# Spreading the 4-bit weight scales with TensorE instead of through DRAM, and making both nibbles in one ScalarE pass

### Which function is being tuned?

```python
# x: (2, 512, 1024); ctx: (2, 1024, 1024); hidden 2752; GROUP 64
x = x + fake_quant(layernorm(x)) @ fake_quant(ctx)
def dequant_q40(w, s, out_features, in_features):   # one int32 holds one packed byte
    msb = w >> 4
    lsb = (w & 15 ^ 8) - 8
    g = jnp.concatenate([msb, lsb], axis=1).reshape(-1, GROUP)
    return (g * s[:, None]).reshape(out_features, in_features)
y = layernorm(x)
h = silu(y @ W1.T) * (y @ W3.T)          # W1, W3: 2752 x 1024
x = x + h @ W2.T                         # W2: 1024 x 2752
```

### What does the change do?

The DRAM store and the broadcast reads of the scales are gone. Each unit's scales lie in a stripe of 32 partitions; TensorE multiplies a stripe by a 0/1 matrix (`picks`), which puts every scale on the partitions that need it, into two PSUM banks (one for each nibble); ScalarE copies both banks into `s_bc`, with the nibbles interleaved. This is done for each unit and piece: 80 more matmuls and 40 more copies. One ScalarE pass multiplies the packed int32 by 4096 into int32; read as two int16, its halves are the low and the high nibble. VectorE's shift is gone; it multiplies the interleaved cells, one instruction for each piece (two for the first four units), and the matmuls read the weights with a step of two elements. The low piece of h moves from GpSimd to VectorE, the refinement of 1/std and its two products move from GpSimd to ScalarE, and the low parts of the scales to VectorE. `raw` has 4 slots in place of 3 and `s_bc` 4 in place of 5, up accumulators use 3 banks in place of 4, and the first three turns of h share one bank. The scale load is half as large and comes after the fourth part of ctx, and x brings the four quantization scalars with it.

```diff
+STRIPE = 32
+IN_STRIPE = 4
+IN_BLOCK = 2 * IN_STRIPE
+S_BLOCKS = -(-NU // IN_BLOCK)
+S_ROWS = [P, P, P // 2]
+MATRICES = 3
+PICKS = 2 * IN_STRIPE
...
-RAW_SLOTS = 3
+RAW_SLOTS = 4
 NIB_SLOTS = 3
 W_SLOTS = 4
-S_SLOTS = 5
-NIB_LEAD = 3
+S_SLOTS = 4
...
+HOSTED = {0: [2], 1: [3], 2: [4, 5]} | {u: [u + 3] for u in range(3, NU - 3)}
+AFTER_PART = {(0, 0): [(0, 1), (1, 1)], (0, 1): [(2, 0)], (0, 2): [(2, 1)], (2, 0): [(4, 0)], (2, 1): [(4, 1)],
+              (2, 2): [(5, 0), (5, 1)]}
+AFTER_PART |= {(u, p): [(HOSTED[u][0], p)] for u in HOSTED if u not in (0, 2) for p in range(PIECES)}
+LATE_SPREAD = 15
...
+def spread_banks(v, piece):
+    if v < FIRST_SPREADS:
+        return ((6, 7), (2, 3))[v]
+    if v < LATE_SPREAD:
+        return ((6, 7), (4, 5))[piece]
+    return ((0, 1), (2, 3))[piece]
...
-        wdq = sb("wdq", [P, W_SLOTS, PIECES, NIBS, UP_CHI * BANK], F16)
-        s_bc = sb("s_bc", [P, S_SLOTS, NIBS, PIECES * BANK], F16)
+        wdq = sb("wdq", [P, W_SLOTS, PIECES, UP_CHI * BANK, NIBS], F16)
+        s_bc = sb("s_bc", [P, S_SLOTS, PIECES, BANK, NIBS], F16)
         raw = sb("raw", [P, RAW_SLOTS, UP_CHI * BANK], I32)
-        nibs = sb("nibs", [P, NIB_SLOTS, NIBS, UP_CHI * BANK], I16)
-        x2 = sb("x2", [P, D], F32)
+        nibs = sb("nibs", [P, NIB_SLOTS, UP_CHI * BANK], I32)
...
-            def spread(u):
-                b = scale_slot(u)[1]
-                sp.wait_ge(s_stored[b], 16)
-                if u >= S_SLOTS:
-                    sp.wait_ge(weighed, weighed_to(u - S_SLOTS, 1, 1))
-                quad, b = scale_slot(u)
-                r0 = scale_row(quad, u % 2 if u < UP_UNITS else DOWN[u - UP_UNITS][1])
-                src = s_store[b:b + 1, r0:r0 + S_STEP * (S_ROWS - 1) + 1:S_STEP, :].rearrange("b p n -> p b n")
-                sp.dma_start(s_bc[:, u % S_SLOTS, :, :].rearrange("p j n -> p (j n)"),
-                             src.to_broadcast([S_ROWS, S_COPIES, NIBS * PIECES * BANK])
-                             ).then_inc(s_spread[u % S_SLOTS], 16)
...
-            for ch in range(NC_):
-                pool.wait_ge(h_hi, ch + 2)
-                for (low, whole), (high, _) in zip(h_cells(1, ch), h_cells(0, ch)):
-                    nc.gpsimd.tensor_tensor(low, whole, high, ALU.subtract).then_inc(h_lo, 1)
...
-            def take_apart(u):
...
+            def shift(u):
                 act.wait_ge(raw_in[u % RAW_SLOTS], 32 * (u // RAW_SLOTS + 1))
-                src = raw[:, u % RAW_SLOTS, 0:flat(u)]
                 if u >= NIB_SLOTS:
-                    act.wait_ge(weighed, weighed_to(u - NIB_SLOTS, 0, 1))
-                nc.scalar.activation(nibs[:, u % NIB_SLOTS, 0, 0:flat(u)], src, ACT.Copy, scale=1.0 / 16,
-                                     bias=-7.5 / 16).then_inc(high_ok, 1)
-                if u >= NIB_SLOTS:
-                    act.wait_ge(weighed, weighed_to(u - NIB_SLOTS, 1, 1))
-                nc.scalar.copy(nibs[:, u % NIB_SLOTS, 1, 0:flat(u)], src).then_inc(cast_ok, 1)
+                    act.wait_ge(weighed, weighed_to(u - NIB_SLOTS, 1))
+                nc.scalar.activation(nibs[:, u % NIB_SLOTS, 0:flat(u)], raw[:, u % RAW_SLOTS, 0:flat(u)], ACT.Copy,
+                                     scale=float(2 ** LOW_SHIFT)).then_inc(nib_ok, 1)
+            def hold_scales(v, piece):
+                n = UNITS[v][1]
+                b0, b1 = spread_banks(v, piece)
+                act.wait_ge(spread_ok, spread_no(v, piece) + 1)
+                if v >= S_SLOTS:
+                    act.wait_ge(weighed, weighed_to(v - S_SLOTS, piece))
+                dst = s_bc[:, v % S_SLOTS, piece, 0:n, :]
+                dst = (dst if piece else dst.bitcast(BF16)).rearrange("p n j -> p j n")
+                nc.scalar.copy(dst, ps[:, b0:b1 + 1, 0:n]).then_inc(held_ok, 1)
...
+            link(nc.scalar.activation(l(TMP), l(RSTD), ACT.Copy, scale=l(VAR)))
+            link(nc.scalar.activation(l(TMP), l(TMP), ACT.Copy, scale=l(RSTD)))
+            link(nc.scalar.activation(l(TMP), l(TMP), ACT.Copy, scale=-0.5, bias=1.5))
+            link(nc.scalar.activation(l(RSTD), l(RSTD), ACT.Copy, scale=l(TMP)))
+            nc.scalar.activation(l(SAR), l(RSTD), ACT.Copy, scale=k(SA)).then_inc(inner_ok, 1)
+            nc.scalar.activation(l(SHR), l(RSTD), ACT.Copy, scale=k(SH)).then_inc(inner_ok, 1)
...
+                for v in HOSTED.get(u, []):
+                    for piece in range(PIECES):
+                        hold_scales(v, piece)
+                    if v >= NIB_SLOTS:
+                        shift(v)
...
-            def low_nibbles(u):
-                dve.wait_ge(cast_ok, u + 1)
-                cells = nibs[:, u % NIB_SLOTS, 1, 0:flat(u)]
-                nc.vector.tensor_scalar(cells, cells, LOW_SHIFT, None, ALU.logical_shift_left).then_inc(low_ok, 1)
-            def weigh(u, i, j0, j1):
+            def weigh(u, piece, k0, k1):
                 chi, n = UNITS[u]
-                if i == 0 and j0 == 0:
+                if piece == 0 and k0 == 0:
                     if u >= W_SLOTS:
                         dve.wait_ge(unit_used, u - W_SLOTS + 1)
-                    dve.wait_ge(s_spread[u % S_SLOTS], 16 * (u // S_SLOTS + 1))
-                if i == 0:
-                    dve.wait_ge((high_ok, low_ok)[j0], u + 1)
-                src = nibs[:, u % NIB_SLOTS, j0:j1, 0:flat(u)].rearrange("p j (k n) -> p j k n", k=chi)
-                dst = wdq[:, u % W_SLOTS, i, j0:j1, 0:flat(u)].rearrange("p j (k n) -> p j k n", k=chi)
-                by = s_bc[:, u % S_SLOTS, j0:j1, BANK * i:BANK * i + n]
-                by = (by if i else by.bitcast(BF16)).rearrange("p j (k n) -> p j k n", k=1).to_broadcast([P, j1 - j0, chi, n])
-                nc.vector.tensor_tensor(dst, src, by, ALU.mult).then_inc(weighed, 1)
-            def weigh_nibble(u, nib):
-                for i in range(PIECES):
-                    weigh(u, i, nib, nib + 1)
+                    dve.wait_ge(nib_ok, u + 1)
+                if k0 == 0:
+                    dve.wait_ge(held_ok, spread_no(u, piece) + 1)
+                src = nibs[:, u % NIB_SLOTS, n * k0:n * k1].bitcast(I16).rearrange("p (k n) -> p k n", k=k1 - k0)
+                dst = wdq[:, u % W_SLOTS, piece, n * k0:n * k1, :].rearrange("p (k n) j -> p k (n j)", k=k1 - k0)
+                by = s_bc[:, u % S_SLOTS, piece, 0:n, :]
+                by = (by if piece else by.bitcast(BF16)).rearrange("p (k n) j -> p k (n j)", k=1)
+                nc.vector.tensor_tensor(dst, src, by.to_broadcast([P, k1 - k0, NIBS * n]), ALU.mult).then_inc(weighed, 1)
...
+            def hidden_lo(ch):
+                dve.wait_ge(h_hi, ch + 2)
+                for (low, whole), (high, _) in zip(h_cells(1, ch), h_cells(0, ch)):
+                    nc.vector.tensor_tensor(low, whole, high, ALU.subtract).then_inc(h_lo, 1)
...
+            for u in range(2, NU):
+                weigh_piece(u, 0)
+                if u % 2 == 0 and 4 <= u < UP_UNITS + 4:
+                    hidden((u - 4) // 2)
+                if u % 2 == 1 and 5 <= u < UP_UNITS + 5:
+                    hidden_lo((u - 5) // 2)
+                weigh_piece(u, 1)
...
+            def spread(v, piece):
+                b, pair, _ = scale_place(v)
+                n = UNITS[v][1]
+                pe.wait_ge(s_lo_ok if piece else s_hi_ok, b + 1)
+                e = spread_no(v, piece)
+                if e == 0:
+                    pe.wait_ge(picks_ok, PICKS)
+                if e == 1:
+                    pe.wait_ge(rbias_ok, 1)
+                if e >= 2:
+                    pe.wait_ge(held_ok, e - 1)
+                if v == LATE_SPREAD:
+                    if piece == 0:
+                        pe.wait_ge(silu_ok, NC_)
+                    else:
+                        pe.wait_ge(hT_ok, ONE_BANK_TURNS)
+                    pe.wait_ge(h_ok, NC_ if piece else NC_ - 1)
+                for nib in range(NIBS):
+                    r0 = STRIPE * (NIBS * pair + nib)
+                    src = s_parts[r0:r0 + STRIPE, b, piece, 0:n]
+                    ins = nc.tensor.matmul(ps[:, spread_banks(v, piece)[nib], 0:n], picks[r0:r0 + STRIPE, pick(v), :],
+                                           src if piece else src.bitcast(BF16), start=True, stop=True)
+                ins.then_inc(spread_ok, 1)
...
+                for part, (row, piece) in enumerate(((0, 0), (1, 0), (0, 1))):
+                    for half in range(2 if u < FINE else 1):
+                        k0, k1 = (chi // 2 * half, chi // 2 * half + chi // 2) if u < FINE else (0, chi)
+                        pe.wait_ge(weighed, weighed_to(u, piece) - (1 - half if u < FINE else 0))
+                        for nib in (HIGH, LOW):
+                            if u == 0:
+                                pe.wait_ge(xT_lo if row else xT_hi, 2 - nib)
+                            if up:
+                                turned, tile = xT, UP_CHI * (1 - nib)
+                            else:
```

(177 more changed lines are left out.)

373 lines of the change are left out of this document (134 added, 239 removed).

### Where does the old version spend its time?

One profiled execution on the slowest core, in us unless ns is written; L12 is line 12 of the kernel. 1 busy time (PEld: TensorE's weight loads), 2 busy tenths in 40 slices (PEclk: granted clock), 3 DMA queues, 4 the chain that ended last, 5 costly groups with the idle time before them and its releaser, 6 DMA issues.

```text
span 163.5 us, 1867 instructions; the slowest of 8 cores (150.8 to 163.5 us)
## 1 busy us (share of the span) xinstructions
PE 119.6 (73%) x648; PEld 60.7 (37%) x648; DVE 115.4 (71%) x148; ACT 97.3 (60%) x94; POOL 41.3 (25%) x42
## 2 busy tenths in 40 slices
PE   0392499731998910999999905999996996089992
PEld 0382144521953400344444404345443442043540
DVE  0353969933999605999979979985999999800312
ACT  3067387879153089968296396399498895050210
POOL 1100009700199990031002002002002039900000
PEclk9999579995799985589999995799999999857998
DMA  3799999629999999999999999999999699000011
GB/s 82 235 261 249 370 312 317 246 35 249 299 287 298 329 239 263 371 218 266 251 238 257 264 233 264 268 230 272 258 264 250 169 199 223 12 4 0 0 64 64
DMA packets 11688, 35.60 MB, mean 218 GB/s; under 512 B 1568, under 2 KB 2976, under 8 KB 11680
## 3 DMA queue, kind: packets, MB, share of 16 engines
q1 hardware_dynamic: 11392, 35.43, 81.6%
q10 hardware_dynamic: 288, 0.07, 0.3%
HBM read 33.66 MB, written 1.84 MB: 217 GB/s over the span
## 4 chain that ended last, share of the span: by engine, by line
DMA 35%; ACT 13%; issue 11%; PE 10%; POOL 9%; DVE 9%; POOLq 6%; SPq 6%; DVEq 0%; ACTq 0%
DMA raw<-in_packed 19%; DMA late<-in_scales 10%; PE ps L858 9%; ACT nibs L470 7%; POOLq L131 6%; DVE wdq L672 4%; DMA s_bc<-s_store 4%; SPq L327 4%; ACT nibs L465 2%; POOL ln L404 2%; DMA s_store<-s_parts 2%; ACT hT L492 2%; DVE s_parts L610 2%; POOL late L388 1%; DVE nibs L654 1%
## 5 line engine op out<-in xcount | busy, mean ns | idle before, releaser
L672 DVE TENSOR_TENSOR wdq<-nibs,s_bc 128x2048 f16<-128x2048 int16 (+4 forms) x64 | 75.5, 1229 | 10.9 <-DMA s_bc<-s_store 5.4
L858 PE MATMUL ps<-wdq,xT 128*128 128x512 f16 (+1 forms) x288 | 62.7, 381 | 12.8 <-DVE wdq L672 12.8
L858 PEld LDWEIGHTS ps<-wdq,xT 128*128 128x128 f16 x288 | 29.1, 105 | 45.2 <-issue 13.1
L465 ACT ACTIVATE nibs<-raw 128x2048 int16<-128x2048 int32 (+3 forms) x20 | 31.8, 1590 | 22.3 <-DMA raw<-in_packed 21.8
L430 POOL TENSOR_TENSOR late<-late 128x512 f16<-128x512 f32 (+2 forms) x7 | 16.7, 2396 | 65.3 <-ACT late L484 65.3
L858 PE MATMUL ps<-wdq,hT 128*128 128x512 f16 x132 | 31.7, 399 | 0.0
L470 ACT CAST nibs<-raw 128x2048 int16<-128x2048 int32 (+3 forms) x20 | 31.3, 1565 | 0.0
L858 PEld LDWEIGHTS ps<-wdq,hT 128*128 128x128 f16 x132 | 13.3, 102 | 16.1 <-issue 3.0
L654 DVE TENSOR_SCALAR nibs<-nibs 128x2048 int16<-128x2048 int16 (+3 forms) x20 | 14.8, 741 | 4.1 <-ACT nibs L470 3.9
L492 ACT COPY hT<-ps 128x1024 f16<-128x1024 f16 (+2 forms) x12 | 8.4, 746 | 14.6 <-PE ps L880 14.6
L880 PE MATMUL ps<-ident,late 128*128 128x128 f16 x66 | 6.1, 252 | 12.9 <-POOL late L430 12.9
(11 more groups left out here) (80 smaller groups left out, 66.0 us busy)
## 6 DMA issues: line engine op xcount, KB each, us to landing
raw<-in_packed SPq DMA_DIRECT2D x28, 512.0 KB, 12.5
s_bc<-s_store SPq DMA_DIRECT2D x20, 512.0 KB, 15.5
wdq<-in_ctx SPq DMA_DIRECT2D x7, 512.0 KB, 13.1
late<-in_scales SPq DMA_DIRECT2D x2, 512.0 KB, 14.7
s_store<-s_parts SPq DMA_DIRECT2D x2, 512.0 KB, 5.8
raw<-in_packed SPq DMA_DIRECT2D x4, 256.0 KB, 6.6
raw<-in_packed SPq DMA_DIRECT2D x4, 192.0 KB, 14.5
x<-in_x SPq DMA_DIRECT2D x1, 512.0 KB, 5.8
```

The source lines that it names most:

```text
L465: nc.scalar.activation(nibs[:, u % NIB_SLOTS, 0, 0:flat(u)], src, ACT.Copy, scale=1.0 / 16, bias=-7.5 / 16).then_inc(high_ok, 1)
L672: nc.vector.tensor_tensor(dst, src, by, ALU.mult).then_inc(weighed, 1)
L858: ins = nc.tensor.matmul(ps[:, acc_bank(u), 0:n], turned[:, row, tile + kk, :], w, start=(first and kk == 0), stop=(last and kk == chi - 1))
```

### How long did it take before?

| what | value |
|---|---|
| median of 3 runs | 168.03 us (166.64 to 169.04) |
| span of the profiled execution, slowest of 8 cores | 163.5 us (cores 150.8 to 163.5) |
| PE busy | 119.6 us (73%) |
| DVE busy | 115.4 us (71%) |
| ACT busy | 97.3 us (60%) |
| POOL busy | 41.3 us (25%) |
| DMA moved | 35.60 MB, mean 218 GB/s |

### What was predicted before the run?

The prediction took TensorE to bound the changed kernel: 25.6 us removed, less 15.6 us of spreading matmuls and 2 us of waits, net 8, called about 10 us off 168. It predicted 158 us, between 152 and 166.

### Faster or slower?

Change in run time: +2.7%.

The changed kernel takes 172.1 us (median) against 168.5 us before, 1.027 times as long (95% interval 1.017 to 1.037). Forecast were 158 us in a range of 152 to 166, so the time lies outside it and on the other side. Run once more beside other kernels, the changed kernel took 170.1 us against 169.6 us, with a ratio of 1.023 (1.011 to 1.035). The profiled execution has a span of 170.7 us. (The ratios leave disturbed runs out, and the medians do not; that is why 170.1 and 169.6 give less than their ratio.)

The account below looks back on a forecast made before the run.

Parts of the forecast that it names:

- the whole forecast gain of 10: Whole kernel: 25.6 us removed less 15.6 and 2 added, net 8, some more for the slowest core: about 10 us off 168.
- Waits on ScalarE's longer queue and turns that share a bank: Turns of h sharing one bank, and waits on ScalarE's longer queue, were put at 2 us added.
- busy sums: For each up unit, ScalarE's work with silu and the cast of h takes roughly 4.8 us, under TensorE's 6.2.
- TensorE's added work: 80 spreading matmuls on TensorE, about 70 counted at 0.223 us: 15.6 us added, all on the path.
- The removed waits: Waits and slow clock removed across the kernel, first unit's DRAM round trip included: 7.5 + 2.4 + 5.7 + 8 + 2 = 25.6 us.
- The 7.48 us wait behind GpSimd's scaling: At 58 to 65 us TensorE waits 7.48 us behind ScalarE, itself waiting for GpSimd's scaling; the change removes it.
- 7.5 + 2.4 + 2: Removed: 7.5 us wait at 58 to 65 us, 2.4 us slow clock after it, 2 us first-unit DRAM round trip.
- the full DMA engines: At 90 to 100 us TensorE is busy 4.29 of 10 us with DMA engines full; about 5.7 us removed.
- GpSimd's late subtraction: Near the end a 10.12 us GpSimd subtraction makes TensorE wait 5.91 us, then slow clock; 8 us removed.
- The way to the other side that I named: Weights read at two-element steps stream slower: 15% on 372 matmuls is 12 us, time about 170 us; slower overall had 0.09.

### Why was the prediction wrong?

**The main cause.** The changed kernel is slower because of the order of ScalarE's program. In each turn of its loop it first takes the scale copies of the unit three ahead, the second of which can't start before TensorE is two thirds through the present unit, then the 1.91 us pass over packed cells, and only then the copy of the turned h, silu and the high part of h, which TensorE needs soonest. With nothing changed but this order, the same instructions take 152.4 us, 0.915 of before, and not 1.027 of it. The order cost about 18 us, more than the whole forecast gain of 10: 13.6 us of TensorE's waits after 97 us, of which the reordering leaves 0.4, and the slow clock behind them. The Trainium skill ("TensorE: Matmul & The Clock Gate", section "Architectural detail: the array is 16× 32×32, not 1× 128×128") says that ACT and DVE work strictly first in, first out. The traces agree: ScalarE was idle for 1.38 and 0.91 us at 93 to 96 us while a turned h lay ready for it since 91.9 us.

**"Waits on ScalarE's longer queue and turns that share a bank: 2 us."** This is the step that failed. The forecast put 2 us on these waits, and they took 13.6 us, with the slow clock behind them about 18. I compared busy sums: 4.8 us of ScalarE for a unit, under TensorE's 6.2. The sum itself was short, for it left out the 1.0 us copy of the turned h: with the better order ScalarE is busy for 11.60 us in two units with turns that take 13.41 us together (97.34 to 110.75 us), 5.8 us for each. That is still under TensorE's 6.7, and TensorE does not wait there, so the size of the sum is not what failed. It says nothing of when a result comes. In the changed kernel ScalarE waits 37.9 us in all for TensorE's spreading matmuls, and such a wait pushes back what stands behind it (with the better order 18.1 us of them are left, and TensorE loses 0.4 us):

```profile
ACT s_bc L408 <- PE ps L788: 37.9, 25, 5.1
```

The line is from the list of waits of the changed kernel: who waited, who ended the waits, us in total, times, longest. One bank for the first turns makes the second turn wait for the first one's copy, 2.17 and 2.18 us; but with the copies taken first these waits are 0 with the same single bank, so the bank alone costs nothing. Whether a second bank would have hidden the late copies was not tried.

**The same order carried on through VectorE.** The change also put the low part of h into VectorE's queue. VectorE then stood still for 9.58 us at 112 to 121 us for ScalarE's high part of h, so its next weights and `hidden` came late, and TensorE waited 3.86 us for that with a spreading matmul whose bank it frees. The line of VectorE in the changed kernel:

```profile
121.17 0.69 DVE L649 TENSOR_TENSOR late<-late 128x512 f16<-128x512 f32 x1 [9.58 <-ACT late L422]
```

With only the copies of the turned h taken first (157.7 us), the wait of 3.86 us was still there; with silu and the high part of h first as well (152.4 us), 0.38 us of it was left. The move itself is sound: made alone in the kernel before, it brought about 6 us (0.964 of before).

**TensorE's added work: 15.6 us.** Right in size. The 80 matmuls are busy 15.2 us, and an up unit takes 6.25 us from start to start in place of 5.17 us: 0.85 us for four spreading matmuls of 0.21 us and 0.24 us for the slower reading of the weights (below). With ScalarE reordered TensorE is the bound: 152.4 us against 138.8 us without 56 of them and without their copies, 13.5 us for work priced at 12.5 us (56 x 0.223).

**The removed waits: 25.6 us.** Right in kind. The 7.48 us wait behind GpSimd's scaling is gone. By the turn of h after the ninth unit the changed kernel is 3 us ahead of where the kernel before stood (its matmuls of that unit ended at 94.2 us, the changed one's at 91.3 us), for which the terms give 7.5 + 2.4 + 2 less 40 spreading matmuls of 0.223 us, 3.0 us. That the two agree so well is partly luck: the matmuls of the first unit begin 7.3 us earlier (32.91 against 40.22 us), not 2, and a wait of 3.98 us for a scale copy, from 37.8 to 41.75 us, that no term had takes back over half of that.

One term was put down to the full DMA engines, 5.7 us at 94 to 100 us. The trace of the kernel before shows the chain in between: TensorE waited for GpSimd's low part of h, which waited for ScalarE's silu and high part of h, and these stood behind passes over packed cells whose transfers came late.

```profile
93.82 1.91 ACT L465 ACTIVATE nibs<-raw 128x2048 int16<-128x2048 int32 x1 [2.66 <-DMA raw<-in_packed]
...
99.90 1.89 PE L880 MATMUL ps<-ident,late 128*128 128x128 f16 x16 [5.71 <-POOL late L430]
```

So the kernel before already had results that TensorE awaited behind ScalarE's work for a later unit. The changed kernel has no wait at the turn after that unit and one of 2.17 us at the next, and with the new order both are 0. The 8 us put on GpSimd's late subtraction were right: 8.5 us on that stretch with the subtraction on VectorE. Had the order been the good one, the sum would have been too careful: 0.915 of 168 is 154 us, against 158 forecast.

**The way to the other side that I named,** slower matmuls from weights read at a step of two elements, did happen, at under a third of the 15% feared. Each group of 24 matmuls of the kernel before (first fence) and of the changed kernel with the spreading left out (second fence), start and length:

```profile
113.91 5.34 PE L858 MATMUL ps<-wdq,xT 128*128 128x512 f16 x24
119.08 5.34 PE L858 MATMUL ps<-wdq,hT 128*128 128x512 f16 x24
```

```profile
96.12 5.57 PE L829 MATMUL ps<-wdq,xT 128*128 128x512 f16 x24
101.53 5.57 PE L829 MATMUL ps<-wdq,hT 128*128 128x512 f16 x24
```

From start to start that is 5.17 us before and 5.41 us with the step, 0.215 and 0.225 us for a matmul, 4.6% more; over 372 matmuls 3.7 us that the forecast's sum did not have. The spreading matmuls, which read without a step, take 0.21 us in the same kernel (2.23 us for two of them and eight others, less 8 x 0.225). That the step is the reason was not tried by itself. The Trainium skill ("SBUF — State Buffer", section "Specifications (TRN2)") gives lines of 16 bytes, full bandwidth from two hits on a line on, and a penalty for each crossing to a new line. A step of 4 bytes makes four hits on a line, so the first part is met, but lines are crossed twice as often as without a step. The trace has 4.6% more, and no run here shows whether the crossings are the reason.

### What carries over to other kernels?

When two engines begin to hand each other work in both directions, busy sums no longer bound the time: write down, for one period, when the next instruction of each engine that works in order can start, and put behind the results that another engine awaits all that itself has to wait for that engine. Here the order of five statements in one engine's loop decided between 1.027 and 0.915 of the old time. Look at the stage where a new consumer joins (here the first turn of h), since the stages before it ran without a hole.

### What did the runs show of the hardware?

- A GpSimd subtraction of 128x512 that mostly takes 1.16 us took 10.12 us in the kernel before, from 133.35 to 143.47 us. VectorE worked without a hole until 142.5 us, and it ended 1 us after that. The Trainium skill ("SBUF — State Buffer", section "🔬 SBUF: two separate sides") says that the two engines take a port pair by an exclusive lock for one whole instruction, and the one that comes second is blocked. The trace fits this in part: the subtraction ended 1 us after VectorE's work, but VectorE began over ten instructions meanwhile, so it would have had to be kept out again and again. What it waited for in those 10 us no run here shows. On VectorE it takes 0.68 us.
- A ScalarE copy of 1024 float32 from two PSUM banks into interleaved 16-bit cells takes 1.31 us, more than twice the 0.586 us for 512 from one.
- A matmul of 64 columns over 32 rows takes about 0.12 us against 0.21 us for one of 512 columns: a pair with 8 others behind it takes 2.04 us and not 2.23.
- Matmuls that read their moving operand at a step of two 16-bit elements took 0.225 us each, and contiguous ones in the kernel before 0.215 us; the step was not tried by itself.
- After waits of 2.18 and 3.86 us the granted clock is 0.85 and 0.83 on average over a stretch of 10 us, so for part of it at the lower of the levels of 1.2 and 2.4 GHz, and eight matmuls take 3.23 and 3.59 us in place of 1.97. A wait does not always do it: behind the first one, of 2.17 us, eight matmuls took 1.96 us in the changed kernel, and 3.44 us in the one with the narrow spreading matmuls.
